# Layer-norm sums from the residual's addition and from ScalarE's squares in a graph-attention kernel on one core

### What is the reference?

```python
z_l = h @ W_lang.T;  z_g = h @ W_grav.T;  v = h @ W_V.T          # h = x, (128, 128, 512)
zn  = z_l / max(norm(z_l), EPS)
A_l = max(zn @ zn.T, 0) * not_eye
d2  = max(sq + sq.T - 2 * z_g @ z_g.T, 0)                        # sq = sum(z_g * z_g)
A_g = exp(-d2 / (2 * sigma**2)) * not_eye
K_l = row_stochastic(A_l * adj);  K_g = row_stochastic(A_g * adj)
K   = w_l * K_l + (1 - w_l) * K_g                                # w_l = sigmoid(gate_logit)
y   = layernorm(x + (K @ v) @ W_O.T)                             # (r - mean) / sqrt(var + 1e-5)
```

### What does the change do?

The residual's addition becomes a scalar_tensor_tensor that also sums its output over the features; one small operation makes the negated means of the four graphs. ScalarE squares the centred rows (Square with the negated mean as bias) and sums the squares, writing the unread elements over tiles that are dead at that time. VectorE's four bn_stats and seven of the small operations per group go, and the variance comes from the sum of squares in one. VectorE's four block transposes, which all stood among the low parts of T, are spread over the iteration, with one left there. ScalarE's normalising moves from ahead of and between the first high parts of T to behind the second, third, fourth and sixth. GpSimd scales the transposed edges in two halves. In the last iteration VectorE waits for the layer-norm factors of the group before ahead of the last residual, where it waited for them behind it. The diff, without the declarations of tiles and semaphores:

```diff
--- before.py
+++ after.py
...
@@ -612,8 +612,30 @@
                                   x_group[:, :, q * P:(q + 1) * P].rearrange("b (j p) d -> p (b j) d", p=Q))\
                         .then_inc(blocks_loaded[parity][q], 16)
 
+            unread = [t[:].rearrange("p b n -> p (b n)") for t in (m_l, s_l)]
+
+            def centre(g, slot, b):
+                if g is LAST:
+                    act.wait_ge(mean_made, g + b + 1)
+                else:
+                    act.wait_ge(mean_made, g + 1)
+                if g is LAST or g is LAST - 1:
+                    act.wait_ge(s_scaled_made, NG)
+                else:
+                    act.wait_ge(edges_l_made, g + DEPTH)
+                if b >= 2:
+                    act.wait_ge(centred, GB * g + b - 1)
+                nc.scalar.activation(unread[b % 2], x_nodes[slot][:, b], ACT.Square, bias=ln_mean[:, b:b + 1],
+                                     accum_out=ln_square[:, b:b + 1]).then_inc(centred, 1)
+
             def iteration(g, parity, before=2, ahead=True, x_next=None):
+                if before == 2:
+                    centre(g - DEPTH, parity, 0)
+                    centre(g - DEPTH, parity, 1)
                 copy_pl(g, 0)
+                if before == 2:
+                    centre(g - DEPTH, parity, 2)
+                    centre(g - DEPTH, parity, 3)
                 copy_pl(g, 1)
                 if not before:
                     act.wait_ge(wvo_made, C)
@@ -624,20 +646,12 @@
                 split_v(g, parity, 2)
                 exp_g(g)
                 split_v(g, parity, 3)
-                if before == 2:
-                    normalise(g - DEPTH, parity, 0)
-                    normalise(g - DEPTH, parity, 1)
-                split_t(g + 1, 0)
-                if before == 2:
-                    normalise(g - DEPTH, parity, 2)
-                split_t(g + 1, 1)
-                if before:
-                    split_k(g - 1)
-                split_t(g + 1, 2)
-                if before == 2:
-                    normalise(g - DEPTH, parity, 3)
-                for t in range(C - 1, NT):
+                for t in range(NT):
                     split_t(g + 1, t)
+                    if t == 1 and before:
+                        split_k(g - 1)
+                    if t in (1, 2, 3, 5) and before == 2:
+                        normalise(g - DEPTH, parity, {1: 0, 2: 1, 3: 2, 5: 3}[t])
                 if ahead:
                     act.wait_ge(v_made, GB * (g + 1))
                     for b in range(GB):
@@ -659,6 +677,10 @@
                 for b in range(GB):
                     normalise(g - DEPTH, parity, b)
                 split_k(g, last=True)
+                for b in range(GB):
+                    centre(g - 1, 1 - parity, b)
+                for b in range(GB):
+                    centre(g, parity, b)
                 for b in range(GB):
                     normalise(g - 1, 1 - parity, b)
                 normalise(g, parity, 0)
@@ -856,7 +878,7 @@
                 nc.vector.tensor_tensor(coef[:, 2], coef[:, 1], mix[:], ALU.mult).then_inc(coef_made, 1)
 
             def sum_k(g):
-                dve.wait_ge(scaled_made, g + 1)
+                dve.wait_ge(scaled_made, 2 * (g + 1))
                 nc.vector.tensor_tensor(kt_whole[:], edges_t[:, 0], edges_t[:, 1], ALU.add).then_inc(kt_made, 1)
 
             def scale_last(g):
@@ -868,7 +890,7 @@
             def sum_k_last(g):
 
                 dve.wait_ge(scaled_l_made, 1)
-                dve.wait_ge(scaled_made, g + 1)
+                dve.wait_ge(scaled_made, 2 * g + 1)
                 nc.vector.tensor_tensor(kt_whole[:], edges[:, 0], edges[:, 1], ALU.add).then_inc(kt_made, 1)
 
             def split_k(g, last=False):
@@ -878,31 +900,24 @@
             def residual(g, slot, b):
                 dve.wait_ge(o_made, GB * g + b + 1)
                 dve.wait_ge(x_loaded[slot][b], loads(g, slot))
-                nc.vector.tensor_tensor(x_nodes[slot][:, b], ring[b][:], x_nodes[slot][:, b], ALU.add)\
-                    .then_inc(resid_made, 1)
-
-            def bn(g, slot, b):
+                nc.vector.scalar_tensor_tensor(out=x_nodes[slot][:, b], in0=ring[b][:], scalar=1.0,
+                                               in1=x_nodes[slot][:, b], op0=ALU.mult, op1=ALU.add,
+                                               accum_out=ln_sum[:, b:b + 1]).then_inc(resid_made, 1)
+
+            def means(g, first=False):
+                dve.wait_ge(resid_made, GB * (g + 1))
+                if not first:
+                    dve.wait_ge(ln_ready, g)
+                nc.vector.tensor_scalar(ln_mean[:], ln_sum[:], -1.0 / D, None, ALU.mult).then_inc(mean_made, 1)
+
+            def mean_last(g, b):
                 dve.wait_ge(resid_made, GB * g + b + 1)
-                nc.vector.bn_stats(stats[:, b], x_nodes[slot][:, b]).then_inc(stats_made, 1)
+                nc.vector.tensor_scalar(ln_mean[:, b:b + 1], ln_sum[:, b:b + 1], -1.0 / D, None, ALU.mult)\
+                    .then_inc(mean_made, 1)
 
             def layernorm_start(g):
-
-                dve.wait_ge(stats_made, GB * (g + 1))
-
-
-                step = 5 * g
-                nc.vector.tensor_tensor(ln_part[:, 0], stats[:, :, 1], stats[:, :, 4], ALU.add).then_inc(ln_part_made, 1)
-                nc.vector.tensor_tensor(ln_part[:, 1], stats[:, :, 1], stats[:, :, 4], ALU.subtract)\
-                    .then_inc(ln_part_made, 1)
-                nc.vector.tensor_tensor(ln_part[:, 2], stats[:, :, 2], stats[:, :, 5], ALU.add).then_inc(ln_part_made, 1)
-                dve.wait_ge(ln_part_made, step + 3)
-                nc.vector.tensor_tensor(ln_part[:, 3], ln_part[:, 1], ln_part[:, 1], ALU.mult).then_inc(ln_part_made, 1)
-                nc.vector.tensor_scalar(ln_part[:, 4], ln_part[:, 2], 1.0 / D, LN_EPS, ALU.mult, ALU.add)\
-                    .then_inc(ln_part_made, 1)
-                nc.vector.tensor_scalar(ln_mean[:], ln_part[:, 0], -0.5, None, ALU.mult)
-                dve.wait_ge(ln_part_made, step + 5)
-                nc.vector.scalar_tensor_tensor(out=ln_var[:], in0=ln_part[:, 3], scalar=0.25, in1=ln_part[:, 4],
-                                               op0=ALU.mult, op1=ALU.add).then_inc(var_made, 1)
+                dve.wait_ge(centred, GB * (g + 1))
+                nc.vector.tensor_scalar(ln_var[:], ln_square[:], 1.0 / D, LN_EPS, ALU.mult, ALU.add).then_inc(var_made, 1)
                 dve.wait_ge(var_made, g + 1)
                 nc.vector.tensor_scalar(ln_var_half[:], ln_var[:], -0.5, None, ALU.mult)
                 nc.vector.tensor_scalar(ln_root[:, 0].bitcast(I32), ln_var[:].bitcast(I32), -0.5, ROOT_MAGIC,
@@ -912,25 +927,25 @@
                 if before == 2:
                     for b in range(GB):
                         residual(g - DEPTH, parity, b)
-                    bn(g - DEPTH, parity, 0)
+                    means(g - DEPTH, first=g is DEPTH)
                 mask_diagonal(g, 0)
-                if before == 2:
-                    bn(g - DEPTH, parity, 1)
-                    bn(g - DEPTH, parity, 2)
                 mask_diagonal(g, 1)
                 if not before:
                     for b in range(GB):
                         turn_x(1, 1, b)
                 diagonal(g)
                 make_q(g)
+                if before == 2:
+                    layernorm_start(g - DEPTH)
                 split_v(g, parity, 0)
                 add_s(g)
-                if before == 2:
-                    bn(g - DEPTH, parity, 3)
-                    layernorm_start(g - DEPTH)
+                if ahead:
+                    turn_x(g + AHEAD, parity, 0)
                 split_v(g, parity, 1)
                 add_d(g, before)
                 mask_l(g)
+                if ahead:
+                    turn_x(g + AHEAD, parity, 1)
                 split_v(g, parity, 2)
                 if before:
                     sum_k(g - 1)
@@ -938,32 +953,29 @@
                 split_v(g, parity, 3)
                 edges_lt(g, before)
                 edges_gt(g)
-                turned = 0
+                if ahead:
+                    turn_x(g + AHEAD, parity, 2)
                 for t in range(NT):
                     split_t(g + 1, t)
                     if t == 1 and before:
                         split_k(g - 1)
+                    if t == 2 and ahead:
+                        turn_x(g + AHEAD, parity, 3)
                     if t == 3:
                         coefficients(g)
-                    if t in (1, 2, 5, 6) and ahead:
-                        turn_x(g + AHEAD, parity, turned)
-                        turned += 1
 
             def last_iteration(g, parity):
                 slot = parity
                 for b in range(GB):
                     residual(g - DEPTH, slot, b)
-                bn(g - DEPTH, slot, 0)
+                means(g - DEPTH)
                 mask_diagonal(g, 0)
-                bn(g - DEPTH, slot, 1)
-                bn(g - DEPTH, slot, 2)
```

(31 more changed lines are left out.)

### What did one profiled run look like?

How to read it: one execution, slowest core, us unless ns; L and a number is a source line. 1 busy time by engine, 2 the same in 40 slices (tenths; PEclk the granted TensorE clock), 3 DMA queues, 4 the chain that set the end, 5 groups by cost and what they waited for, 6 DMA issues and landing times.

```text
span 1222.4 us, 19511 instructions
## 1 busy us (share of the span) xinstructions
PE 1161.8 (95%) x5817; PEld 959.3 (78%) x5817; DVE 916.6 (75%) x1785; ACT 455.1 (37%) x802; POOL 519.1 (42%) x1016
## 2 busy tenths in 40 slices
PE   9979899999999999999999999999999999999994
PEld 8868787777878788777778888778877888788883
DVE  5565876876768777877787787778778777768977
ACT  5323143433234433244443333444323344433333
POOL 1132434535434535434545543454444444444422
PEclk9989899999989999999999999999999999999997
DMA  9116354444553445453445455444545534462233
GB/s 250 29 15 124 52 127 77 106 123 116 99 115 68 123 124 120 95 128 79 102 121 129 90 125 119 82 107 122 129 96 119 124 84 103 119 129 69 80 95 138
DMA packets 164604, 129.88 MB, mean 106 GB/s; under 512 B 56160, under 2 KB 121824, under 8 KB 164576
## 3 DMA queue, kind: packets, MB, share of 16 engines
q1 hardware_dynamic: 105440, 100.16, 29.2%
q10 hardware_dynamic: 59136, 29.37, 16.8%
HBM read 95.75 MB, written 33.74 MB: 106 GB/s over the span
## 4 chain that ended last, share of the span: by engine, by line
issue 31%; DMA 25%; POOL 20%; DVE 9%; PE 9%; ACT 3%; POOLq 2%; SPq 1%; DVEq 0%; ACTq 0%
DMA coef_dram<-coef 12%; DMA wl_raw<-coef_dram 9%; PE ring L330 5%; POOL xt_lo L1086 4%; DMA scale_dram<-row_scale 3%; POOL ln_root L1043 3%; DVE t_lo L681 2%; POOL ln_root L1045 2%; POOL ln_root L1041 2%; POOL ln_root L1047 2%; POOL edges L1066 2%; DVE degree L846 2%; DVE xt_whole L690 1%; ACT t_hi L526 1%; ACT wo_raw L604 1%
## 5 line engine op out<-in xcount | busy, mean ns | idle before, releaser
L330 PE MATMUL ring<-xt_hi,u_hi 128*128 128x512 f32 x640 | 254.3, 397 | 15.5 <-DVE t_lo L681 15.1
L1086 POOL TENSOR_TENSOR xt_lo<-xt_whole,xt_hi 128x512 fp32r<-128x512 f32 x128 | 161.5, 1296 | 238.4 <-ACT xt_hi L526 238.4
L681 DVE TENSOR_TENSOR t_lo<-ring,t_hi 128x512 fp32r<-128x512 f32 x256 | 169.1, 671 | 123.7 <-ACT t_hi L526 123.5
L330 PE MATMUL ring<-xt_lo,u_hi 128*128 128x512 f32 x640 | 251.0, 392 | 0.0
L330 PE MATMUL ring<-xt_hi,u_lo 128*128 128x512 f32 x640 | 250.8, 392 | 0.0
L349 PE MATMUL ring<-wvo_hi,xt_hi 128*128 128x512 f32 x512 | 205.8, 402 | 0.0
L351 PE MATMUL ring<-wvo_hi,xt_lo 128*128 128x512 f32 x512 | 199.8, 390 | 0.0
L350 PE MATMUL ring<-wvo_lo,xt_hi 128*128 128x512 f32 x512 | 199.5, 390 | 0.0
L526 ACT ACTIVATE t_hi<-ring 128x512 fp32r<-128x512 f32 x256 | 151.4, 591 | 112.1 <-PE ring L330 109.4
L526 ACT ACTIVATE v_hi<-ring 128x512 fp32r<-128x512 f32 x128 | 76.5, 598 | 252.1 <-PE ring L351 252.0
L330 PEld LDWEIGHTS ring<-xt_hi,u_hi 128*128 128x128 f32 x640 | 121.2, 189 | 52.1 <-DVE t_lo L681 27.4
(11 more groups left out here) (137 smaller groups left out, 1993.6 us busy)
## 6 DMA issues: line engine op xcount, KB each, us to landing
x_blocks<-in_x ACTq DMA_DIRECT2D x112, 256.0 KB, 12.4
wo_raw<-in_x SPq DMA_DIRECT2D x64, 256.0 KB, 7.7
wv_raw<-in_x SPq DMA_DIRECT2D x64, 256.0 KB, 7.5
out_y<-wo_raw SPq DMA_DIRECT2D x64, 256.0 KB, 2.7
out_y<-wv_raw SPq DMA_DIRECT2D x64, 256.0 KB, 2.3
wl_raw<-coef_dram SPq DMA_DIRECT2D x31, 512.0 KB, 8.2
wg_raw<-scale_dram SPq DMA_DIRECT2D x31, 256.0 KB, 4.3
x_blocks<-in_x SPq DMA_DIRECT2D x16, 256.0 KB, 10.1
```

Of the source, the lines that this page charges most:

```text
L330: last = nc.tensor.matmul(out, lhsT, rhs, start=(n == 0), stop=(n == len(pairs) - 1))
L681: return nc.vector.tensor_tensor(out, whole, hi.bitcast(F32), ALU.subtract)
L1086: nc.gpsimd.tensor_tensor(xt_lo[parity][:, :, b], xt_whole[b][:], xt_hi[parity][:, :, b].bitcast(F32), ALU.subtract).then_inc(xt_lo_made, 1)
```

### What were the times without the change?

| what | before |
|---|---|
| median of three executions | 1230.53 us |
| profiled execution: time, span | 1224.53 us, 1222.4 us |
| TensorE matmul, busy | 1161.8 us (95%) |
| VectorE, busy | 916.6 us (75%) |
| ScalarE, busy | 455.1 us (37%) |
| GpSimd, busy | 519.1 us (42%) |
| mean granted TensorE clock | 0.983 |
| the loop, 120 to 1,150 us: TensorE busy | 997.44 of 1,030 us |
| the end, 1,190 to 1,222.4 us: TensorE busy | 15.03 of 32.4 us |

### What happened to the run time?

Run time went down by 3.3%.

The changed kernel takes 1189.26 us (median of four, 1187.47 to 1190.59), the kernel before in the same comparison 1230.1 us. The ratio is 0.9668, 95% interval 0.9638 to 0.9699: 3.3% faster, 41 us by the medians. The two profiled executions lie 34 us apart (spans 1222.4 and 1188.5 us).

The account below looks back on a forecast made before the run. The prediction took TensorE, busy 95% of the span, to bound the loop. From 1230.5 us it took 32 us for the loop and added 4 us for the end: 1202.5 us, predicted as 1203, range 1189 to 1220.

Parts of the forecast that it names:

- TensorE bounds the loop, and what can be won are its waits for low parts of T: Loop: TensorE, busy 95% of the span, sets the pace; work off VectorE pays only where a matmul waits for it.
- The loop gains 32 of a possible 43 us: Loop: matmul waits total at least 19 us, about 43 at 0.35 us for each of 48; the change clears 32 us.
- What gains it: Each group: fewer VectorE statistics, three transposes (0.70 us each) and two normalisations moved bring low parts one to two us earlier.
- The end gets 4 us longer: End: VectorE waits out GpSimd's Newton steps before the last residual, squares in series before the seed; 4 us net.
- The way to the slower side: Loop: late transposes of P and Q or first projections cost the gain plus 0.3 us per group; about 1244 us, slower 0.07.

### Why was the prediction right, and where its reasons were off?

**The outcome and its main cause.** The prediction was 1203 us, range 1189 to 1220; the kernel takes 1189.26 us, ratio 0.9668 (0.9638 to 0.9699). That is 0.3 us inside the range, and two of the four executions were below it. The cause is the move of ScalarE's normalising from ahead of the first high part of T to behind the second. With that move alone the kernel before ran at a ratio of 0.9619 (0.9578 to 0.9660), on another chip, as all single parts of the change that are named here; the kernel before takes 1208 us there. In the kernel before a loop of latencies ran from group to group: coefficients, 18.5 us through DRAM, GpSimd's scaling and Newton steps, the normalising, the high and low parts of T, the next coefficients. That loop took about 36 us, and TensorE's work in a group takes 33.9; the move takes the high and low parts of T out from behind the normalising. With the order untouched and GpSimd's Newton steps cut from three to one (which leaves out accuracy) the same loop fell below TensorE's work, ratio 0.9615 (0.9560 to 0.9670).

**TensorE bounds the loop, and what can be won are its waits for low parts of T.** The first half was wrong. TensorE was busy 95% of the span, and still a group took 35.7 us where its work takes 33.9: the loop above, in which TensorE has no part, set the pace. The waits for low parts were where this came to light, and there the second half held: in 400 us these waits of the weight loads went from 28.2 us in 48 to 6.0 us in 8. The Trainium skill (Perfetto Trace Analysis, Identifying the Most-Contended Engine) says that matmul busy share is no good measure of how close a kernel is to the roofline, and the trace agrees: the share went only from 95% to 96% while the time fell by 3.3%.

**The loop gains 32 of a possible 43 us.** Both figures were too small. The profiled pair shows 42.5 us (a group went from 35.7 to 34.2 us). More than 43 could be won: 29 groups at 33.9 us take 983 us, and the kernel before took 64 us more, the changed kernel still 21 more, the kernel before with the normalising alone moved 6 more. So it is chance that the 43 us, reckoned from 48 waits at about 0.35 us, lie so near the 42.5. What holds the remaining 21 us was not tried; in the changed kernel VectorE waits 19.9 us in 400 for GpSimd's edges ahead of the degrees, a wait that the kernel before does not show.

**What gains it.** The prediction counted three things together: VectorE without its statistics, transposes out of the low parts, and the normalising moved. The first is wrong. With the new sums alone, and both orders as before, the kernel was slower, ratio 1.0125 (1.0087 to 1.0164), with VectorE at 809.9 us of work in place of 916.6; a longer end takes about 4 of these 15 us, and the rest is open. The second adds nothing once the third is there: with the transposes put back the change is as fast by ratio, 0.9660 (0.9594 to 0.9725). It shortens the same loop where the normalising stays in it, for two of the transposes stand there ahead of the coefficients: with the new sums and the normalising in its old place, the kernel took 1223.2 us with the transposes in theirs and 1203.9 with them spread. The third is the whole gain. The normalising alone moved gives 1161.7 us, with the transposes spread as well 1167.7, and with the new sums in place of the spread transposes 1170.6: by these medians the other two parts cost 6 and 9 us, though single executions of one kernel lie up to 12 us apart. I saw the 3.5 us that ScalarE waited for the factors and took it for one delay among several. I did not ask what made the factors late. The page of before hints at it: of the chain that ended last, 31% is issue, in which no wait is seen, but DMA has 25%, GpSimd 20% and TensorE 9%, with coefficients through DRAM as its first two lines, in a kernel whose TensorE is busy 95% of the time.

**The end gets 4 us longer.** Right: from the first of the last aggregates to the end it is 21.3 us, where it was 16.7, and from the last projection it is 3.3 us longer. VectorE waits 3.65 us for GpSimd's factors ahead of the last residual.

**The start was left out.** The spread transposes also run in the first groups, where the blocks of x are not there yet: VectorE waited 15.5 us for them in the second group and TensorE 7.0 us behind it. The first aggregate of all comes 5.3 us later (131.7 us for 126.4). On the other chip it came at 129.6 and 132.7 us in the two kernels with the transposes spread, and at 121.1 to 126.0 us in the four without. This loss took back half of what the loop gained beyond the 32 us, and helped to keep the time inside the range.

**The way to the slower side** (squares and transposes make P, Q or the first projections late) came about at the start alone, where the 7.0 us stand ahead of a projection. In the loop TensorE waited 0.9 us in 400 for the copy of P. The four squares take 0.72 us each and a read of the sum 0.19 us, in time in which ScalarE waited before.

### What carries over to other kernels?

When a tightly scheduled kernel shows small waits of the bounding engine in every iteration, follow the chain of waits past the engine that is named last: if it comes back to its own start one iteration later without passing through the bounding engine, its latency is the period, and work taken off the helpers beside it gains nothing, as the statistics here. Look then for an operation that waits in an in-order queue only because of its place, like a normalising ahead of a copy that does not need it, and move it behind the copy. A reordering made for the steady state also runs in the first iterations, where the data that it now asks for earlier may not have landed.

### What did the runs show of the hardware that I had not expected?

A GpSimd operation on 128x4 elements takes 0.20 us undisturbed and mostly 0.52 to 0.56 us beside certain operations of VectorE; the three Newton steps and the bias thus take 5.4 us in the loop (514.6 to 520.0 us in the kernel before) and 3.6 us at its end. Of 787 such operations in the kernel before, 129 took over 0.4 us, and each of these ended within 0.1 us behind the end of a VectorE operation that reads two operands in SBUF. None of the other 658 ran inside an operation of that kind of over 0.4 us, while 292 of them ran inside another VectorE operation of that length (a transpose, a statistic, one that reads PSUM). The other way round, VectorE's masking with two operands in SBUF took 2.80 us from 512.42 us on, while GpSimd scaled the edges from 512.27 to 514.68 us, and 0.68 us in the groups before and after. The Trainium skill (SBUF — State Buffer, SBUF: two separate sides) says that a VectorE operation with two SBUF inputs and a GpSimd operation that reads SBUF exclude each other, the later one waiting for the whole of the earlier. This trace agrees, in that pair and in the 129.

The store of 4 KB of coefficients took 8.8 to 12.4 us until the load behind it could be issued in the kernel before (median 11.3 us; 529.90 to 542.29 us is one of the longest), and 8.7 to 12.2 us with the normalising moved (median 10.8): on a chain from group to group this small transfer costs more than any computation in it. What of it is queueing behind other transfers was not tried.
